# All six embedding tables loaded at the head of the DMA queue, ahead of the weights

## Chip, core and metric

One core of a Trainium2 chip runs the whole program. The metric is the device time of one execution in microseconds (us). The engines are called by short names: PE is TensorE, DVE is VectorE, ACT is ScalarE, POOL is GpSimd and SP is SyncE, the engine that issues nearly all transfers here.

## The reference, cut to what matters

A recommendation model on 2048 rows of 24 fields. Each field picks one of 1000 embedding rows of 32 numbers. A small gate per field scales them, all 276 pairs of fields go through a bilinear product, once with plain and once with gated embeddings, and a small network follows.

```
e = emb[x + OFFSETS]                          # 2048 x 24 x 32
z = e.mean(axis=2)
A = relu(relu(z @ se_w1.T) @ se_w2.T)
v = e * A[:, :, None]
p(t) = (einsum('bpe,pef->bpf', t[:, I], bl_W) + bl_b) * t[:, J]
h = bn_relu(concat(p(e), p(v)) @ w1 + b1)     # 64 wide
h = bn_relu(h @ w2 + b2)                      # 32 wide
out = sigmoid(h @ w3 + b3)
```

## The kernel before

**Tiling.** The batch is cut into four chunks of 512 rows (n = 0 to 3), the fields into six blocks of four (J = 0 to 5, so that four fields of 32 fill 128 partitions). For each chunk, PE makes 72 groups of products into PSUM tiles `Y` (L484), DVE adds the bias and multiplies by the partner field (L792), and PE contracts the result with the first layer's weights `mlpW` into `sums` (L498). The order of these steps, with the preparation of the next chunk's embeddings in between, is a list written out ahead (`steps`).

**Where the embeddings come from.** For chunks 1 to 3 POOL gathers the rows (L440), 288 gathers in all. For chunk 0 PE picks them instead: the 1000 rows of each field lie as 125 partitions of 8 rows in a table (`tables[J]`, 500 KB for the four fields of a block), DVE cuts the table in two steps into three bf16 parts (`cut_table`, L730 and L732), DVE makes a one-hot matrix of 2048 columns for each k of 8 (`hots`, L743, four slots), and PE multiplies (`pick_rows`, L552, 12 matmuls for each k). `hot_used` counts the one-hots that PE has used, 8 per block. What the one-hots are compared with are the indices spread over the partitions: PE does this in `spread_rows(u)` (L535), two for each block, one at k = 0 and one at k = 4 of the block before, and ACT takes the result in `take_spread(u)` (L605). Each of the two waits for the other: `spread_rows(u)` needs take u - 1.

**The weights.** `w_low` (1344 KB) is loaded into a part of `EV`. ACT casts it to float32r (`w_high`, in a part of `Q`, L662), DVE subtracts to get the low part (L747), and 16 transfers from SBUF to SBUF spread both into `pairW` (`spread_weights`, four pieces). `up` is treated in the same way (L664, L751). In ACT's program the two casts stand right before `take_spread(4)`, the first of block 2. The first multiplications of DVE need all four `pairW` pieces.

**The places.** Before the contraction starts, `mlpW` is free: its first quarter is loaded early, and the other three quarters hold three table slots and the two parts of two blocks in work. So tables 3, 4 and 5 wait until tables 0, 1 and 2 have been used, and pieces 1 to 3 of `mlpW` wait for all six.

**The queue of SP** before: `x`, tables 0 and 1, `w_low`, `up`, table 2, `gate_down`, `pair_bias`, `mlpW` piece 0, then for c = 0 to 3 table c + 3 (as far as there is one) and the four transfers of `spread_weights(c)`, then `mlpW` 1 to 3, the small vectors, and the transfers of the stacks (L385), which wait for the low part of a block (`lo_ready`).

**The stage between picks and products.** After the last pick, PE sums the gates' hidden layer (`gate_hidden`, L462), ACT and DVE turn it (L633 to L761), PE makes the gates (L471), DVE multiplies them in (`gate_blocks`, L767, three instructions), ACT takes the high part of block 0 (L652) and DVE the low part (`low`, L773); from these the stack is built, and PE's first product (L484) needs it.

Of the kernel before, what the change touches and what calls it, by code (L numbers as in the profile page):

```python
# [5 lines left out]
F32 = mybir.dt.float32  # L6
# [4 lines left out]
ALU = mybir.AluOpType  # L11
# [3 lines left out]
FIELDS_PER_BLOCK = 4  # L15
# [10 lines left out]
MLP_PIECES = 4  # L26
# [1 line left out]


PICK = 8  # L30
TABLE_SLOTS = 3
PART_SLOTS = 2
HOT_SLOTS = 4
SPREAD_SLOTS = 2
# [98 lines left out]
def build(nc, x, emb, pair_weights, mlp_weights, biases, down, up, vectors1, vectors2, second, third, out):  # L133
    B, F = x.shape
    rows, E = emb.shape
    vocab = (rows - 1) // F
    M1, M2 = second.shape[0] // 2, second.shape[1] // 2
    NB = F // FIELDS_PER_BLOCK
# [6 lines left out]
    NG = len(groups)  # L145
    NPAIR = NB // 2
# [46 lines left out]
    with ExitStack() as ctx:  # L193
# [6 lines left out]
        def sem(name):  # L200
            return ctx.enter_context(nc.semaphore(name))
# [35 lines left out]
        VP = vocab // PICK  # L237
        TABLE = FIELDS_PER_BLOCK * PICK * E
        HOT = FIELDS_PER_BLOCK * CB
        spare_mlp = mlpW[:].rearrange("p g a m -> p (g a m)")[0:VP, NG // MLP_PIECES * 2 * M1:]  # L240
        spare_hl = HL[:].rearrange("p j s k b -> p (j s k b)")
        spare_q = Q[:].rearrange("p k s b -> p (k s b)")[0:VP, WP:]
        tables = [spare_mlp[:, k * TABLE:(k + 1) * TABLE] for k in range(TABLE_SLOTS)]
        rests = [spare_mlp[:, (TABLE_SLOTS + k) * TABLE:(TABLE_SLOTS + k + 1) * TABLE] for k in range(PART_SLOTS)]
        lows_at = (TABLE_SLOTS + PART_SLOTS) * TABLE
        lows = [spare_mlp[:, lows_at + k * TABLE // 2:lows_at + (k + 1) * TABLE // 2].bitcast(BF16)
                for k in range(PART_SLOTS)]
        hots = [spare_hl[0:VP, k * HOT // 2:(k + 1) * HOT // 2].bitcast(BF16) for k in range(HOT_SLOTS)]
# [6 lines left out]
        def upper(words):  # L255

            return words.bitcast(BF16).rearrange("p (n two) -> p n two", two=2)[:, :, 1]
# [29 lines left out]
        x_in, base_done, idx_done = sem("x_in"), sem("base_done"), sem("idx_done")  # L287
        names_done, names_ready, x_floated, pick_ready = sem("names_done"), sem("names_ready"), sem("x_floated"), sem("pick_ready")
        x_rows_done, x_turned_ready = sem("x_rows_done"), sem("x_turned_ready")
        table_in = [sem(f"table_in{k}") for k in range(TABLE_SLOTS)]  # L290
        rest_done, parts_ready = sem("rest_done"), sem("parts_ready")
        spread_done, spread_ready = sem("spread_done"), sem("spread_ready")
        hot_ready, hot_used = sem("hot_ready"), sem("hot_used")
# [32 lines left out]
        @block.sync  # L326
        def _(sp):
            sp.dma_start(xs[:], x.rearrange("(t p) f -> p t f", p=PARTS)).then_inc(x_in, 16)

            def load_table(J):  # L330

                if J >= TABLE_SLOTS:
                    sp.wait_ge(hot_used, PICK * (J - TABLE_SLOTS + 1))
                first = J * FIELDS_PER_BLOCK * vocab
                sp.dma_start(tables[J % TABLE_SLOTS].rearrange("p (f k) -> p f k", f=FIELDS_PER_BLOCK),
                             emb[first:first + FIELDS_PER_BLOCK * vocab, :].rearrange(
                                 "(f p k) e -> p f (k e)", f=FIELDS_PER_BLOCK, p=VP)).then_inc(table_in[J % TABLE_SLOTS], 16)

            load_table(0)
            load_table(1)  # L340
            sp.dma_start(w_low, pair_weights).then_inc(w_in, 16)
            sp.dma_start(up_raw, up).then_inc(up_in, 16)
            load_table(2)
            sp.dma_start(gate_down[:].rearrange("p j r -> p (j r)"), down).then_inc(down_in, 16)
            sp.dma_start(pair_bias[:], biases).then_inc(bias_in, 16)

            def spread_weights(c):

                cols = slice(c * WP, (c + 1) * WP)
                sp.wait_ge(hi_w, 1)  # L350
                for q in (0, 1):
                    sp.dma_start(pairW[q * E:(q + 1) * E, cols].bitcast(F32),
                                 w_high[c * E:(c + 1) * E, :].bitcast(F32)).then_inc(pairW_in[c], 16)
                sp.wait_ge(lo_w, 1)
                for q in (2, 3):
                    sp.dma_start(pairW[q * E:(q + 1) * E, cols].bitcast(F32),
                                 w_low[c * E:(c + 1) * E, :]).then_inc(pairW_in[c], 16)

            def load_mlp(c):
                part = slice(mlp_groups[c].start, mlp_groups[c].stop)  # L360
                sp.dma_start(mlpW[:, part, :, :].rearrange("p g a m -> p (g a m)"),
                             mlp_weights[:, part.start * 2 * M1:part.stop * 2 * M1]).then_inc(mlpW_in[c], 16)

            load_mlp(0)
            for c in range(W_PIECES):
                if c + TABLE_SLOTS < NB:
                    load_table(c + TABLE_SLOTS)
                spread_weights(c)
            sp.wait_ge(hot_used, PICK * NB)
            for c in range(1, MLP_PIECES):  # L370
                load_mlp(c)
            sp.dma_start(vec1[:], vectors1).then_inc(vectors_in, 16)
            sp.dma_start(vec2[:], vectors2).then_inc(vectors_in, 16)
            sp.dma_start(w2s[:], second).then_inc(vectors_in, 16)
            sp.dma_start(w3s[:], third).then_inc(vectors_in, 16)

            def build_stack(i, n):
                I, r = i // 4, i % 4
                at, slot = field_at(i, n)
                sp.wait_ge(lo_ready, n * NB + I + 1)  # L380
                if at >= STACK_SLOTS:
                    before, its_chunk = field_before(i, n)
                    sp.wait_ge(y_done, its_chunk * NG + last_of_field[before] + 1)
                for q in range(4):
                    sp.dma_start(stack[q * E:(q + 1) * E, slot, :, :].bitcast(F32),  # L385
                                 HL[r * E:(r + 1) * E, I % 2, :, q % 2, :].bitcast(F32)).then_inc(stack_in[slot], 16)

            def swap(J, n):

                sp.wait_ge(lo_ready, n * NB + J + 1)  # L390
                if last_full_of_block[J] is not None:
                    sp.wait_ge(q_done, n * NG + last_full_of_block[J] + 1)
                where = ev_slot(J, n)
                sp.dma_start(EV[0:E, where, :, :], EV[3 * E:4 * E, where, :, :]).then_inc(swapped[J], 16)

            low_at = {J: g for g, J in SPLIT_AT.items()}

            for n in range(NCH):
                for i in users[0:4]:
                    build_stack(i, n)  # L400
                swap(0, n)
                for g in range(NG):
                    for i in users[4:]:
                        freed = last_of_field[users[users.index(i) - STACK_SLOTS]] + 1 if users.index(i) >= STACK_SLOTS else 0
                        if g == max(low_at[i // 4], freed):
                            build_stack(i, n)
                    for J in range(1, NB):
                        if g == max(low_at[J], last_full_of_block[J] + 1):
                            swap(J, n)

            sp.wait_ge(prob_done, 1)
            sp.dma_start(out.rearrange("(n b) -> n b", b=CB), probs).then_inc(stored, 16)
            sp.wait_ge(stored, 16)
# [33 lines left out]
        def _(pe):  # L447
# [91 lines left out]
            def pick_rows(J):  # L539
                slot = (J // 2) % 2  # L540
                pe.wait_ge(parts_ready, J + 1)
                if J == 4:
                    pe.wait_ge(en_ready, 1)
                parts = (upper(tables[J % TABLE_SLOTS]), upper(rests[J % PART_SLOTS]), lows[J % PART_SLOTS])
                for k in range(PICK):
                    if k % 4 == 0 and J + 1 < NB:
                        spread_rows(2 * (J + 1) + k // 4)
# [165 lines left out]
        def _(dve):  # L713
# [9 lines left out]

            def cut_table(J):

                dve.wait_ge(table_in[J % TABLE_SLOTS], 16 * (J // TABLE_SLOTS + 1))
                if J >= PART_SLOTS:
                    dve.wait_ge(hot_used, PICK * (J - PART_SLOTS + 1))
                table, rest = tables[J % TABLE_SLOTS], rests[J % PART_SLOTS]
                nc.vector.tensor_tensor(rest, table, upper(table), ALU.subtract).then_inc(rest_done, 1)  # L730
                dve.wait_ge(rest_done, J + 1)
                nc.vector.tensor_tensor(lows[J % PART_SLOTS], rest, upper(rest), ALU.subtract).then_inc(parts_ready, 1)  # L732

            cut_table(0)
            for J in range(NB):
# [9 lines left out]
                if J == 1:  # L745
                    dve.wait_ge(hi_w, 1)
                    nc.vector.tensor_tensor(w_low.bitcast(F32R), w_low, w_high.bitcast(F32), ALU.subtract).then_inc(lo_w, 1)  # L747
                    dve.wait_ge(hi_up, 1)
                    for q in (1, 3):
                        part = gate_up[q * E:(q + 1) * E, :]  # L750
                        nc.vector.tensor_tensor(part, up_raw[q * E:(q + 1) * E, :], part.bitcast(F32), ALU.subtract  # L751
                                                ).then_inc(up_ready, 1)

            def sum_hidden(n):
                dve.wait_ge(z_even, n + 1)
# [49 lines left out]

            sum_hidden(0)
            split_hidden(0)
            for k in range(NPAIR):
                gate_blocks(k, k, 0)
            low(0, 0)  # L810
            dve.wait_ge(bias_in, 16)
            for c, (n, kind, k) in enumerate(steps):
                if kind == "gates":
# [68 lines left out]
```

## Time and profile before

| | |
|---|---|
| median of 3 runs | 610.54 us (608.96 to 611.2) |
| the profiled execution | 606.23 us |
| its span in the trace | 604.2 us |
| mean granted clock of PE | 0.95 |
| busy PE / DVE / POOL / ACT | 88 / 77 / 48 / 12% |

The profile is of one execution. Times in its rows count from the start of the span. The difference between span and time lies outside what the trace records.

### The profile page before, as it was taken

What the parts mean: (1) busy time and instruction counts of PE and PEld (TensorE: products, weight loads), DVE (VectorE), ACT (ScalarE), POOL (GpSimd) and SP (SyncE); (2) the same over time, 40 slices, a digit from 0 to 9 for tenths busy, and PEclk for the clock granted to TensorE, in tenths of its full rate; (3) what the DMA queues carried; (4) which work ended last, traced back from release to release, by engine and by line L of the source; (5) the groups of instructions that cost most, each with busy time, mean ns of one, the idle gap of its engine ahead of it and who ended that gap; (6) DMA issues with size and microseconds to landing.
All of it is one profiled execution on the core that took longest, in us unless ns stands there. A gap on an engine that the chain in (4) does not pass through costs nothing. (4 is left out here: it accounts for less than half of the span.)

```text
span 604.2 us, 7082 instructions
## 1 busy us (share of the span) xinstructions
PE 533.2 (88%) x2578; PEld 227.4 (38%) x2578; DVE 466.4 (77%) x430; ACT 74.6 (12%) x83; POOL 291.6 (48%) x296
## 2 busy tenths in 40 slices
PE   4686464999999999999999799999997799999983
PEld 1232122444444444444444334344443344444430
DVE  4796345787887988878889687887888599898862
ACT  3411121101002011000002011000020100000014
POOL 5777772477777777777777755770000000000000
PEclk9977786999999999999999899999999799999996
DMA  6777857634425555444265444542651665236510
GB/s 162 187 169 148 156 195 196 158 80 102 128 63 142 138 145 138 100 104 129 59 144 140 115 110 102 126 101 70 141 128 30 148 140 113 63 86 149 128 28 1
DMA packets 47376, 71.93 MB, mean 119 GB/s; under 512 B 14131, under 2 KB 21739, under 8 KB 46191
## 3 DMA queue, kind: packets, MB, share of 16 engines
q1 hardware_dynamic: 38126, 66.76, 45.7%
q0 software_dynamic: 9216, 4.74, 4.3%
q8 instruction: 20, 0.33, 0.2%
q14 instruction: 14, 0.11, 0.1%
HBM read 14.56 MB, written 0.01 MB: 24 GB/s over the span
## 5 line engine op out<-in xcount | busy, mean ns | idle before, releaser
L792 DVE SCALAR_TENSOR_TENSOR Q<-Y,pair_bias,EV 128x1024 f32<-128x1024 f32 (+1 forms) x288 | 356.2, 1279 | 82.4 <-PE Y L484 53.2
L440 POOL DMA_INDIRECT nat<-in_emb,xs x288 | 290.1, 1007 | 112.1 <-issue 86.9
L498 PE MATMUL sums<-Q,mlpW 128*64 128x512 f32 x1152 | 271.6, 604 | 0.0
L484 PE MATMUL Y<-stack,pairW 128*128 128x512 f32 x672 | 191.8, 420 | 22.6 <-DMA stack<-HL 11.9
L484 PEld LDWEIGHTS Y<-stack,pairW 128*128 128x128 f32 x672 | 119.5, 192 | 128.7 <-issue 73.0
L498 PEld LDWEIGHTS sums<-Q,mlpW 128*64 128x64 f32 x1152 | 73.8, 137 | 145.7 <-issue 132.5
L552 PE MATMUL Y<-HL,mlpW 125*32 125x512 bf16 x576 | 42.9, 461 | 21.2 <-DVE HL L743 21.2
L652 ACT CAST HL<-EV 128x1024 fp32r<-128x1024 f32 x24 | 25.1, 1048 | 216.6 <-DMA stack<-HL 189.1
L552 PEld LDWEIGHTS Y<-HL,mlpW 125*32 125x32 bf16 x576 | 16.1, 113 | 47.1 <-DVE HL L743 29.9
L743 DVE TENSOR_SCALAR HL<-Q,H 125x2048 bf16<-125x2048 f16 x48 | 33.1, 751 | 0.9 <-PE Y L552 0.8
L773 DVE TENSOR_TENSOR HL<-EV,HL 128x1024 fp32r<-128x1024 f32 x24 | 29.2, 1215 | 0.0
L625 ACT COPY EV<-Y 128x1024 f32<-128x1024 f32 x12 | 12.2, 1014 | 130.7 <-PE Y L453 101.1
L730 DVE TENSOR_TENSOR mlpW<-mlpW 125x1024 f32<-125x1024 f32 x6 | 7.3, 1222 | 22.4 <-DMA mlpW<-in_emb 22.4
L605 ACT CAST Q<-Y 125x1024 f16<-125x1024 f32 x12 | 12.1, 1012 | 43.2 <-PE Y L535 43.2
L767 DVE SCALAR_TENSOR_TENSOR EV<-Y,EV 128x1024 f32<-128x1024 f32 x12 | 14.4, 1217 | 2.1 <-PE Y L471 2.1
L656 ACT ACTIVATE EV<-sums,vec 64x512 f32<-64x512 f32 x4 | 2.7, 685 | 101.0 <-PE sums L498 101.0
L471 PE MATMUL Y<-a_stack,gate_up 128*128 128x512 f32 x24 | 9.2, 486 | 5.5 <-DVE a_stack L761 4.9
L462 PE MATMUL sums<-EV,gate_down 128*3 128x512 f32 x48 | 12.3, 592 | 0.3 <-ACT EV L625 0.3
L535 PE MATMUL Y<-H 24*125 24x512 f16 x24 | 9.2, 467 | 3.6 <-DVE mlpW L732 1.8
L453 PE MATMUL Y<-ident,nat 128*128 128x128 f32 x72 | 9.4, 274 | 0.3 <-DVE Q L792 0.3
L453 PEld LDWEIGHTS Y<-ident,nat 128*128 128x128 f32 x72 | 8.3, 140 | 2.5 <-issue 0.8
L471 PEld LDWEIGHTS Y<-a_stack,gate_up 128*128 128x128 f32 x24 | 4.8, 222 | 10.6 <-issue 8.2
(50 smaller groups left out, 68.1 us busy)
## 6 DMA issues: line engine op xcount, KB each, us to landing
stack<-HL SPq DMA_DIRECT2D x368, 128.0 KB
nat<-in_emb,xs POOLq DMA_INDIRECT x288
mlpW<-in_mlp_weights SPq DMA_DIRECT2D x4, 1152.0 KB, 9.5
EV<-EV SPq DMA_DIRECT2D x24, 128.0 KB, 2.5
mlpW<-in_emb SPq DMA_DIRECT2D x6, 500.0 KB
pairW<-Q SPq DMA_DIRECT2D x8, 336.0 KB, 9.6
pairW<-EV SPq DMA_DIRECT2D x8, 336.0 KB, 14.9
EV<-in_pair_weights SPq DMA_DIRECT2D x1, 1344.0 KB, 15.9
```

The source lines that it names most:

```text
L440: nc.gpsimd.indirect_dma_start(nat[:, nat_slot(J, n), t, r * E:(r + 1) * E], None, emb, bass.IndirectOffsetOnAxis(ap=xs[:, n * TB + t, f:f ...
L453: mm = nc.tensor.transpose(Y[slot][:, J % 2, t * PARTS:(t + 1) * PARTS], nat[:, nat_slot(J, n), t, :], ident[:])
L462: mm = nc.tensor.matmul(to, gate_down[:, J, :], EV[:, ev_slot(J, n), 0, :], start=(k == 0), stop=(k == NPAIR - 1))
L471: mm = nc.tensor.matmul(Y[slot][:, J % 2, :], gate_up[:, J * PARTS:(J + 1) * PARTS], a_stack[:], start=True, stop=True)
L484: mm = nc.tensor.matmul(Y[slot][:, s, :], pairW[:, tile * PARTS:(tile + 1) * PARTS], stack[:, field_at(i, n)[1], s, :], start=(k == 0), st ...
L498: mm = nc.tensor.matmul(acc(n)[s * M1:(s + 1) * M1, :], mlpW[:, g, s, :], Q[:, where, s, :], start=(g == 0), stop=(g == NG - 1))
L552: mm = nc.tensor.matmul(Y[slot][r * E:(r + 1) * E, J % 2, :], part[:, at:at + E], hots[(J * PICK + k) % HOT_SLOTS][:, r * CB:(r + 1) * CB] ...
L652: nc.scalar.copy(HL[:, J % 2, :, 0, :], EV[:, ev_slot(J, n), :, :]).then_inc(hi_ready, 1)
L743: nc.vector.tensor_scalar(hots[at % HOT_SLOTS], spread_x[J % SPREAD_SLOTS], row_names[:, k:k + 1], None, ALU.is_equal).then_inc(hot_ready, 1)
L767: nc.vector.scalar_tensor_tensor(out=EV[:, first:first + 2, 1, :], in0=Y[slot][:], scalar=0.0, in1=EV[:, first:first + 2, 0, :], op0=ALU.m ...
L773: nc.vector.tensor_tensor(HL[:, J % 2, :, 1, :], EV[:, ev_slot(J, n), :, :], HL[:, J % 2, :, 0, :].bitcast(F32), ALU.subtract).then_inc(lo ...
L792: nc.vector.scalar_tensor_tensor(out=Q[part, at % Q_SLOTS, :, :], in0=Y[slot][part], scalar=pair_bias[part, g:g + 1], in1=EV[part, ev_slot ...
```

## The change

All six tables get slots of their own: 0 to 5 take the first 6144 columns of `mlpW`, the parts in work the other 3072. The six loads stand right behind `x` and wait for nothing; `w_low`, `up`, `gate_down` and `pair_bias` follow, then all sixteen transfers of `spread_weights`. The four pieces of `mlpW` come last, each waiting for the tables that it overwrites: piece 0 for three blocks (`hot_used` 24), piece 1 for five (40), pieces 2 and 3 for all (48). In DVE's program the two subtractions of `up` (L751) move behind the loop over the blocks, and `low(0, 0)` moves between the first and the second of the three `gate_blocks`.

```diff
-        spare_mlp = mlpW[:].rearrange("p g a m -> p (g a m)")[0:VP, NG // MLP_PIECES * 2 * M1:]
+        spare_mlp = mlpW[:].rearrange("p g a m -> p (g a m)")[0:VP]
...
-        tables = [spare_mlp[:, k * TABLE:(k + 1) * TABLE] for k in range(TABLE_SLOTS)]
+        tables = [spare_mlp[:, k * TABLE:(k + 1) * TABLE] for k in range(NB)]
...
             def load_table(J):
-                if J >= TABLE_SLOTS:
-                    sp.wait_ge(hot_used, PICK * (J - TABLE_SLOTS + 1))
...
-            load_table(0)
-            load_table(1)
+            for J in range(NB):
+                load_table(J)
             sp.dma_start(w_low, pair_weights).then_inc(w_in, 16)
             sp.dma_start(up_raw, up).then_inc(up_in, 16)
-            load_table(2)
             sp.dma_start(gate_down[:].rearrange("p j r -> p (j r)"), down).then_inc(down_in, 16)
             sp.dma_start(pair_bias[:], biases).then_inc(bias_in, 16)
...
-            load_mlp(0)
             for c in range(W_PIECES):
-                if c + TABLE_SLOTS < NB:
-                    load_table(c + TABLE_SLOTS)
                 spread_weights(c)
-            sp.wait_ge(hot_used, PICK * NB)
-            for c in range(1, MLP_PIECES):
+            for c in range(MLP_PIECES):
+                last = (mlp_groups[c].stop * 2 * M1 - 1) // TABLE
+                sp.wait_ge(hot_used, PICK * (last + 1 if last < NB else NB))
                 load_mlp(c)
...
                 if J == 1:
                     dve.wait_ge(hi_w, 1)
                     nc.vector.tensor_tensor(w_low.bitcast(F32R), w_low, w_high.bitcast(F32), ALU.subtract).then_inc(lo_w, 1)
-                    dve.wait_ge(hi_up, 1)
-                    for q in (1, 3):
...
+            dve.wait_ge(hi_up, 1)
+            for q in (1, 3):
...
             sum_hidden(0)
             split_hidden(0)
-            for k in range(NPAIR):
+            gate_blocks(0, 0, 0)
+            low(0, 0)
+            for k in range(1, NPAIR):
                 gate_blocks(k, k, 0)
-            low(0, 0)
```

## Rows read from the trace of the kernel before

**Rows 1.** The page: PE's busy line, and the granted clock in 40 slices.
```profile
PE 533.2 (88%) x2578; PEld 227.4 (38%) x2578; DVE 466.4 (77%) x430; ACT 74.6 (12%) x83; POOL 291.6 (48%) x296
PEclk9977786999999999999999899999999799999996
```

**Rows 2.** The page: the chain that ended last, shares of the span by line.
```profile
PE sums L498 11%; PE Y L484 7%; PE Y L589 1%; DMA stack<-HL 0%; PE Y L592 0%; SPq L385 0%; ACT HL L706 0%; DVE HL L773 0%; ACT HL L697 0%; DVE Q L792 0%; DVE stats L804 0%; DVE stats L838 0%; DVE H L799 0%; ACT EV L656 0%; ACT HL L701 0%
```

**Rows 3.** Waits of DVE, 0 to 100 us: total us, times, longest us.
```profile
DVE mlpW L730 <- DMA mlpW<-in_emb: 22.4, 5, 9.0
DVE EV L756 <- ACT EV L633: 4.5, 1, 4.5
```

**Rows 4.** Timeline of DVE, 8 to 102 us: start us, us, instructions, idle before.
```profile
8.98 1.23 DVE L730 TENSOR_TENSOR mlpW<-mlpW 125x1024 f32<-125x1024 f32 x1 [3.67 <-DMA mlpW<-in_emb]
...
16.25 1.23 DVE L730 TENSOR_TENSOR mlpW<-mlpW 125x1024 f32<-125x1024 f32 x1 [2.12 <-DMA mlpW<-in_emb]
...
27.28 1.23 DVE L730 TENSOR_TENSOR mlpW<-mlpW 125x1024 f32<-125x1024 f32 x1 [3.23 <-DMA mlpW<-in_emb]
...
35.32 1.93 DVE L751 TENSOR_TENSOR gate_up<-EV,gate_up 32x768 fp32r<-32x768 f32 x2
37.28 2.75 DVE L743 TENSOR_SCALAR HL<-Q,H 125x2048 bf16<-125x2048 f16 x4
...
52.19 1.23 DVE L730 TENSOR_TENSOR mlpW<-mlpW 125x1024 f32<-125x1024 f32 x1 [4.36 <-DMA mlpW<-in_emb]
...
69.98 1.23 DVE L730 TENSOR_TENSOR mlpW<-mlpW 125x1024 f32<-125x1024 f32 x1 [9.04 <-DMA mlpW<-in_emb]
...
75.99 4.89 DVE L743 TENSOR_SCALAR HL<-Q,H 125x2048 bf16<-125x2048 f16 x7 [0.21 <-PE Y L552]
...
90.84 3.49 DVE L767 SCALAR_TENSOR_TENSOR EV<-Y,EV 128x1024 f32<-128x1024 f32 x3 [1.38 <-PE Y L471]
94.24 1.22 DVE L773 TENSOR_TENSOR HL<-EV,HL 128x1024 fp32r<-128x1024 f32 x1
```

**Rows 5.** Timeline of ACT, 16 to 100 us.
```profile
19.53 2.46 ACT L662 CAST Q<-EV 128x2688 fp32r<-128x2688 f32 x1
...
22.89 1.01 ACT L605 CAST Q<-Y 125x1024 f16<-125x1024 f32 x1 [0.17 <-PE Y L535]
...
92.10 1.04 ACT L652 CAST HL<-EV 128x1024 fp32r<-128x1024 f32 x1 [4.07 <-DVE EV L767]
```

**Rows 6.** Timeline of SP's queue, 0 to 96 us: start and length of an issue.
```profile
3.62 4.16 SPq L341 DMA_DIRECT2D EV<-in_pair_weights  x1
```

**Rows 7.** The page: transfers by line, KB each, median us from issue to landing.
```profile
EV<-in_pair_weights SPq DMA_DIRECT2D x1, 1344.0 KB, 15.9
```

**Rows 8.** Packets, MB and engine share, 5 to 7.5; then windows (granted clock, DMA share, GB/s last).
```profile
q1 hardware_dynamic: 295, 0.30, 33.9%
...
5.00:7.50 2.50, 1.74 (x6) 0.43 (x4) 0.31 (x1) 0.57 (x1) 1.90 (x3) 1.00 0.36 122
8.50:15.00 6.50, 4.58 (x28) 1.48 (x32) 5.11 (x6) 2.12 (x3) 5.22 (x5) 1.00 1.02 252
...
56.00:67.00 11.00, 8.67 (x104) 3.04 (x92) 4.31 (x7) 2.94 (x3) 8.56 (x9) 0.86 1.06 183
84.00:94.00 10.00, 3.63 (x10) 1.84 (x6) 5.21 (x6) 3.50 (x5) 7.56 (x9) 0.66 0.95 365
```

**Rows 9.** Timeline of PE, 12 to 102 us.
```profile
11.52 1.11 PE L535 MATMUL Y<-H 24*125 24x512 f16 x2 [1.77 <-DVE mlpW L732]
...
30.49 5.08 PE L552 MATMUL Y<-HL,mlpW 125*32 125x512 bf16 x48 [4.36 <-DVE HL L743]
...
46.57 2.77 PE L552 MATMUL Y<-HL,mlpW 125*32 125x512 bf16 x48
...
82.41 1.03 PE L462 MATMUL sums<-EV,gate_down 128*3 128x512 f32 x4
...
100.02 2.48 PE L484 MATMUL Y<-stack,pairW 128*128 128x512 f32 x5 [7.50 <-issue]
```

More of the change, by code:

```diff
@@ L30 @@
 PICK = 8
-TABLE_SLOTS = 3
 PART_SLOTS = 2
@@ L239, in build @@
         HOT = FIELDS_PER_BLOCK * CB
-        spare_mlp = mlpW[:].rearrange("p g a m -> p (g a m)")[0:VP, NG // MLP_PIECES * 2 * M1:]
+        spare_mlp = mlpW[:].rearrange("p g a m -> p (g a m)")[0:VP]
         spare_hl = HL[:].rearrange("p j s k b -> p (j s k b)")
         spare_q = Q[:].rearrange("p k s b -> p (k s b)")[0:VP, WP:]
-        tables = [spare_mlp[:, k * TABLE:(k + 1) * TABLE] for k in range(TABLE_SLOTS)]
-        rests = [spare_mlp[:, (TABLE_SLOTS + k) * TABLE:(TABLE_SLOTS + k + 1) * TABLE] for k in range(PART_SLOTS)]
-        lows_at = (TABLE_SLOTS + PART_SLOTS) * TABLE
+        tables = [spare_mlp[:, k * TABLE:(k + 1) * TABLE] for k in range(NB)]
+        rests = [spare_mlp[:, (NB + k) * TABLE:(NB + k + 1) * TABLE] for k in range(PART_SLOTS)]
+        lows_at = (NB + PART_SLOTS) * TABLE
         lows = [spare_mlp[:, lows_at + k * TABLE // 2:lows_at + (k + 1) * TABLE // 2].bitcast(BF16)
@@ L289, in build @@
         x_rows_done, x_turned_ready = sem("x_rows_done"), sem("x_turned_ready")
-        table_in = [sem(f"table_in{k}") for k in range(TABLE_SLOTS)]
+        table_in = [sem(f"table_in{J}") for J in range(NB)]
         rest_done, parts_ready = sem("rest_done"), sem("parts_ready")
@@ L330, in load_table @@
             def load_table(J):
-                if J >= TABLE_SLOTS:
-                    sp.wait_ge(hot_used, PICK * (J - TABLE_SLOTS + 1))
                 first = J * FIELDS_PER_BLOCK * vocab
-                sp.dma_start(tables[J % TABLE_SLOTS].rearrange("p (f k) -> p f k", f=FIELDS_PER_BLOCK),
+                sp.dma_start(tables[J].rearrange("p (f k) -> p f k", f=FIELDS_PER_BLOCK),
                              emb[first:first + FIELDS_PER_BLOCK * vocab, :].rearrange(
-                                 "(f p k) e -> p f (k e)", f=FIELDS_PER_BLOCK, p=VP)).then_inc(table_in[J % TABLE_SLOTS], 16)
-            load_table(0)
-            load_table(1)
+                                 "(f p k) e -> p f (k e)", f=FIELDS_PER_BLOCK, p=VP)).then_inc(table_in[J], 16)
+            for J in range(NB):
+                load_table(J)
             sp.dma_start(w_low, pair_weights).then_inc(w_in, 16)
             sp.dma_start(up_raw, up).then_inc(up_in, 16)
-            load_table(2)
             sp.dma_start(gate_down[:].rearrange("p j r -> p (j r)"), down).then_inc(down_in, 16)
@@ L543, in pick_rows @@
                     pe.wait_ge(en_ready, 1)
-                parts = (upper(tables[J % TABLE_SLOTS]), upper(rests[J % PART_SLOTS]), lows[J % PART_SLOTS])
+                parts = (upper(tables[J]), upper(rests[J % PART_SLOTS]), lows[J % PART_SLOTS])
                 for k in range(PICK):
@@ L724, in cut_table @@
             def cut_table(J):
-                dve.wait_ge(table_in[J % TABLE_SLOTS], 16 * (J // TABLE_SLOTS + 1))
+                dve.wait_ge(table_in[J], 16)
                 if J >= PART_SLOTS:
                     dve.wait_ge(hot_used, PICK * (J - PART_SLOTS + 1))
-                table, rest = tables[J % TABLE_SLOTS], rests[J % PART_SLOTS]
+                table, rest = tables[J], rests[J % PART_SLOTS]
                 nc.vector.tensor_tensor(rest, table, upper(table), ALU.subtract).then_inc(rest_done, 1)
@@ L747, in _ @@
                     nc.vector.tensor_tensor(w_low.bitcast(F32R), w_low, w_high.bitcast(F32), ALU.subtract).then_inc(lo_w, 1)
-                    dve.wait_ge(hi_up, 1)
-                    for q in (1, 3):
-                        part = gate_up[q * E:(q + 1) * E, :]
-                        nc.vector.tensor_tensor(part, up_raw[q * E:(q + 1) * E, :], part.bitcast(F32), ALU.subtract
-                                                ).then_inc(up_ready, 1)
+            dve.wait_ge(hi_up, 1)
+            for q in (1, 3):
+                part = gate_up[q * E:(q + 1) * E, :]
+                nc.vector.tensor_tensor(part, up_raw[q * E:(q + 1) * E, :], part.bitcast(F32), ALU.subtract
+                                        ).then_inc(up_ready, 1)
             def sum_hidden(n):
```

## The prediction

> **What bounds the kernel now.** I read the busy shares first. TensorE (PE) is busy 88% of the span [rows 1], and the chain that ended last consists mostly of PE's own two matmul lines, L498 and L484 [rows 2]. From the first product at 100.02 us on [rows 9] the kernel is a PE-paced loop which the change does not touch, so whatever the change wins or loses must come from the stretch before it and moves the loop as a whole. I therefore read only that stretch.
>
> Next, the waits of VectorE (DVE) in the first 100 us: 22.4 us, in five waits, are `cut_table` waiting for an embedding table [rows 3]. The DVE timeline shows their places: 2.12 us before the second table, 4.36 before the fifth and 9.04 before the sixth [rows 4]. In between DVE is nearly always busy, and PE runs out of one-hots whenever it waits. So the table stage is bound by arriving tables. It ends when PE has done its last pick: T = 82.6 us, beside `gate_hidden` at 82.41 [rows 9]; the last one-hot ends at 80.88 [rows 4].
>
> Last, the queue. One transfer of 1344 KB (`w_low`) is issued at 3.62 and lands 15.9 us later, at 19.5 [rows 6, 7]. ScalarE (ACT) casts it at 19.53, then `up`, and only then takes the spread row number 4 at 22.89 [rows 5]. That fixed order of ACT matters below.
>
> **A table's price.** Between 5 and 7.5 us the queue carries only tables: 295 packets in 2.5 us, keeping 33.9% of the 16 DMA engines busy, which is 5.4 engines' worth [rows 8]. Ten engines have nothing to do while tables go. That is 118 packets per us, so a 500-packet table takes 4.24 us; with the packet of 1024 bytes I use 4.34. When a big transfer runs beside it, a table takes longer: the second table landed by 16.25, 7.27 us after the first at 8.98 [rows 4]. These are the bounds of a table: 4.3 alone, 7.3 in company.
>
> The Trainium skill bears on this (DMA: Bandwidth & Descriptors, section "Why a DMA increments its semaphore by 16 and not by 1"): a transfer uses the largest number of engines, up to 16, that divides the slowest dimension, which for 125 rows is 5. The row's 5.4 agrees with it. That rule speaks against the change: six tables ahead of the weights occupy the same five engines, and weights spread over all sixteen wait there.
>
> **The change part by part.**
>
> *Tables 2 to 5 at the head.* SP's waits for a free slot go, and they no longer queue behind weight transfers. DVE's waits for tables 2, 4 and 5 (3.23, 4.36 and 9.04) disappear, if the tables are in by then.
>
> *`w_low` behind six tables.* This is the cost. Before, `w_low` was accepted 1.2 us before the first table landed (its issue runs 3.62 to 7.78) [rows 6] and landed 19.5 - 8.98 = 10.5 us after that table. Now it has the same place relative to the fifth table, with the sixth beside it as the second was. The fifth lands at 8.98 + 4 x 4.34 = 26.3, so `w_low` lands at W = 26.3 + 10.5 = 36.9, say 37. With every table at 7.3 it would be W = 48.7. I take 37, because between the first table's landing and `w_low`'s acceptance nothing else than gathers is in the queues, as in the 5 to 7.5 row.
>
> *What waits for W.* ACT stands in front of `take_spread(4)`; PE needs its result for `spread_rows(5)` in the middle of block 1; DVE needs `take_spread(5)` for block 2's one-hots. From the rows: the cast of `w_low` to the take is 22.89 - 19.53 = 3.4 us, the take 1.0 [rows 5], PE's spread 1.1 at the low clock [rows 9], the next take 1.0: DVE's block 2 starts at W + 6.6 = 43.6. Before it started at 37.28 [rows 4]. So this point is 6.3 us late. The table stage turns from several small waits into one long one, in block 1. The subtraction L747 that makes the low weights stands in this wait as well: from the end of the cast at W + 2.5 it has 4.1 us, and the cast of the same size took 2.5 [rows 5].
>
> *From block 2 to T.* Before, from 37.28 to the last one-hot at 80.88: 43.6 us, of which 13.4 wait for tables [rows 4]; 30.2 are left, 29.3 of work (16 + 16 one-hots at 0.69 = 22, three cuts at 2.45 = 7.3) and 0.8 of small holds. On top, PE restarts at the low clock: 48 matmuls took 5.08 against 2.77 [rows 9], and only four one-hots can be ahead of it, which I price at 0.7 more. Then 1.7 from last one-hot to T (82.6 - 80.88). T = W + 6.6 + 30.2 + 0.7 + 1.7 = W + 39.2 = 76.2, which is 6.4 us earlier.
>
> *`up` moved behind the loop.* The two instructions of L751 (1.93 us) stood before block 2; there they would now also be in the shadow of the wait. At their new place DVE is idle 4.5 us before L756 [rows 3], so they cost nothing; without that cover 1.9.
>
> *`low(0, 0)` between the gates.* Before, the three L767 ran 90.84 to 94.33 and the low part followed, 94.24 to 95.46; the high part it needs was ready at 93.14 [rows 4, 5]. Now it starts at 93.2: 1.1 us earlier. The stack's transfers wait for it, and PE's first product for them. The other two gates end 1.2 + 1.1 us later than before, near 96.7 in old time, well before the product at 98.9. Gain 1.1.
>
> *Weights behind.* The sixteen `pairW` pieces of 336 KB are issued from W + 2.5. At the 183 GB/s of 56 to 67 us [rows 8] their 5.5 MB need 30 us and end near 70. The first two mlp pieces (1152 KB each at the 365 GB/s of 84 to 94) add 6.5, and end near T. The last two wait for the last pick and land near T + 7, ahead of the stack's transfers at T + 11.8; before, three of them had to. Cost 0; uncovered it would be some 6. Piece 0 of `mlpW` is needed only at the first contraction.
>
> Sum: -6.4 - 1.1 = -7.5 us. The profiled execution took 606.23 (span 604.2), so it would take 598.7; in proportion the median of 610.54 becomes 603.0.
>
> **The rivals.**
>
> 1. *The five engines are slower than 4.3 us a table (slower than before).* For: with all engines busy the chip moved 252 GB/s at a share of 1.02 [rows 8], 15.4 GB/s an engine against about 21 in the table row; every table that shared its time took longer. Against: no big transfer is beside tables 1 to 4 now. At 6.1 us a table (5.4 engines at 15.4) W = 44 and nearly all is lost: -0.5. At 7.3, T = 87.9 and the sum is +5.3 - 1.1 = +4.2, median 614.8. It decides from W = 44.5 on. Chance 0.13.
>
> 2. *PE's clock falls again in DVE's cuts.* The granted clock was 0.50 after each long table wait. For: the granted clock of before dips in every slice that has a table wait [rows 1], and a cut leaves PE about 1.5 us without one-hots in 8. Against: the picks at 46.57, three blocks in, ran at their full 2.77 [rows 9]. Each low stretch costs 5.08 - 2.77 = 2.3, two of them 4.6: sum -2.9, median 607.6. Chance 0.13.
>
> 3. *The tail of weights is late.* If `pairW` runs a tenth slower than 183 GB/s and the mlp pieces follow at T + 4 or later, the stack's transfers stand behind them and 3 us are given back: sum -4.5, median 606. Chance 0.09.
>
> 4. *The tables do not share five engines but spread.* Then 4.4 MB at 252 GB/s puts W at 22, T near 62: sum about -21, median 589. The share of 33.9% is against it. Chance 0.03.
>
> **How the numbers follow.** My forecast has 0.62. A difference of 0.5%, 3.05 us, is about what a measurement of this kernel can tell from none. The forecast is faster by that as long as W stays below 41.5. Faster: 0.57 from the forecast, half of rival 2, two thirds of rival 3 and rival 4: 0.7. Slower: rival 1's upper half and something unseen: 0.13. The rest, 0.17, is within 0.5%. The range: the low end is W at 35 and PE losing nothing on the low clock, -10.5, or 600; the high end must hold rivals 2 and 3 and the middle of rival 1, about no gain, 611. The forecast's own range is 600 to 606.
>
> **What would show it.** Right: DVE has no wait for a table past the second; ACT has one wait of about 17 us ending at `w_low`'s cast near 37; PE and DVE stand still together in block 1 until about 42; block 2's one-hots start at 43.6; `gate_hidden` for the last pair at about 76; the low part 1.0 after its high part, between the gates; first product near 92.5. Wrong: the cast of `w_low` after 41.5, low granted clock between 50 and 76, or mlp pieces landing after the stack's first issue.

## The result: 599.9 us against 609.8, and the profile after

The changed kernel took 599.89 us in the median of four runs (598.4 to 601.61), the kernel before 609.75 (608.24 to 611.2): a ratio of 0.984, interval 0.980 to 0.988. The forecast was 603.0, with a range from 600 to 611, so the time lies 0.1 us under the range; that is less than the four runs differ among themselves. The direction came as forecast, and so did the waits; the gain is 9.9 us where 7.5 was the sum. Ratios and intervals here and below are taken over the fast runs of a kernel alone, medians over all of its runs.

The profiled execution of the changed kernel took 599.77 us, its span is 597.6. First the timeline of DVE in the table stage, which answers to [rows 4]; line numbers have moved up by 3 to 5.

```profile
8.98 1.25 DVE L725 TENSOR_TENSOR mlpW<-mlpW 125x1024 f32<-125x1024 f32 x1 [4.17 <-DMA mlpW<-in_emb]
...
24.36 2.84 DVE L738 TENSOR_SCALAR HL<-Q,H 125x2048 bf16<-125x2048 f16 x4
40.10 2.96 DVE L742 TENSOR_TENSOR EV<-EV,Q 128x2688 fp32r<-128x2688 f32 x1 [12.89 <-ACT Q L657]
44.40 0.75 DVE L738 TENSOR_SCALAR HL<-Q,H 125x2048 bf16<-125x2048 f16 x1 [1.34 <-PE Y L547]
...
66.19 8.15 DVE L738 TENSOR_SCALAR HL<-Q,H 125x2048 bf16<-125x2048 f16 x12
74.38 1.93 DVE L746 TENSOR_TENSOR gate_up<-EV,gate_up 32x768 fp32r<-32x768 f32 x2
79.14 0.69 DVE L751 TENSOR_TENSOR EV<-sums,EV 3x512 f32<-3x512 f32 x1 [2.83 <-ACT EV L628]
...
86.93 1.23 DVE L768 TENSOR_TENSOR HL<-EV,HL 128x1024 fp32r<-128x1024 f32 x1 [1.11 <-ACT HL L647]
88.07 2.35 DVE L762 SCALAR_TENSOR_TENSOR EV<-Y,EV 128x1024 f32<-128x1024 f32 x2
```

After the first table no cut waits for a table any more; before there were four more such waits. In their place is one wait of 12.89 us, whose end is ACT's cast. The subtraction of `up` lies in DVE's idle time at 74.38, and the low part runs between the gates at 86.93. ACT shows what the cast itself waited for, 19.12 us for `w_low` [rows 5]:

```profile
37.63 2.43 ACT L657 CAST Q<-EV 128x2688 fp32r<-128x2688 f32 x1 [19.12 <-DMA EV<-in_pair_weights]
```

and PE stands in the middle of block 1 (timeline of PE, [rows 9]), then picks without a pause longer than 1.1 us until the second pair's `gate_hidden` at 75.99. Of the three `gate_hidden` this is the one that PE starts as the last picks run out, so it marks the end of the table stage; the last pair's follows at 77.46.

```profile
20.79 2.77 PE L547 MATMUL Y<-HL,mlpW 125*32 125x512 bf16 x48
41.76 1.11 PE L530 MATMUL Y<-H 24*125 24x512 f16 x2 [18.19 <-ACT Q L600]
42.80 4.56 PE L547 MATMUL Y<-HL,mlpW 125*32 125x512 bf16 x48
...
75.99 1.03 PE L457 MATMUL sums<-EV,gate_down 128*3 128x512 f32 x4
...
93.45 4.78 PE L479 MATMUL Y<-stack,pairW 128*128 128x512 f32 x10 [7.18 <-issue]
```

The first product comes at 93.45 instead of 100.02, and the span is 6.6 us shorter: behind this point nothing is won or lost (504.2 us to the end in both). The queue of SP tells the order, and the windows the load of the DMA engines (last three columns: granted clock, DMA share, GB/s) [rows 6, 8]:

```profile
1.26 19.75 SPq L332 DMA_DIRECT2D mlpW<-in_emb  x6
21.06 4.12 SPq L338 DMA_DIRECT2D EV<-in_pair_weights  x1
```
```profile
15.00:25.00 10.00, 8.57 (x128) 3.07 (x120) 9.93 (x13) 1.01 (x1) 7.56 (x9) 1.00 0.40 131
...
60.00:70.00 10.00, 9.79 (x148) 3.45 (x148) 9.96 (x14) 2.95 (x3) 7.72 (x8) 1.00 1.01 207
...
80.00:84.00 4.00, 0.64 (x2) 0.57 (x3) 1.37 (x2) 1.74 (x3) 3.08 (x4) 0.57 0.97 387
84.00:90.00 6.00, 2.26 (x6) 1.25 (x4) 4.30 (x4) 1.99 (x2) 4.78 (x5) 0.50 0.19 37
```

Tables alone again run at a share of 0.40, gathers included. Later the engines are nearly full until 84 us, 4 us before the stack's transfers start at 88.2. The small vectors, the last of the weights, land somewhat later than that: where a profile of this kernel shows it, at 85.6 (c2, issued at 79.23 and 6.4 us under way, stack at 87.33) and at 86.2 (c6, 78.93 and 7.3, stack at 87.46), so the margin is then 1.3 to 1.7 us.

### The profile page after: what moved, and what is told of

Its sections match the earlier page's. It is cut to its first block and busy times, and to the rows that moved or that the text cites. A ratio compares the mean times of both kernels' runs of the same rounds, so it can differ in the third digit from the quotient of the medians.

```text
span 597.6 us, 7082 instructions
## 1 busy us (share of the span) xinstructions
PE 527.8 (88%) x2578; PEld 225.0 (38%) x2578; DVE 466.5 (78%) x430; ACT 74.5 (12%) x83; POOL 287.7 (48%) x296
## 5 line engine op out<-in xcount | busy, mean ns | idle before, releaser
L435 POOL DMA_INDIRECT nat<-in_emb,xs x288 | 286.2, 994 | 108.6 <-issue 86.9
L479 PE MATMUL Y<-stack,pairW 128*128 128x512 f32 x672 | 192.0, 420 | 22.0 <-DMA stack<-HL 11.8
L547 PE MATMUL Y<-HL,mlpW 125*32 125x512 bf16 x576 | 37.2, 409 | 2.3 <-DVE HL L738 1.5
L547 PEld LDWEIGHTS Y<-HL,mlpW 125*32 125x32 bf16 x576 | 13.7, 102 | 25.7 <-DVE HL L738 11.7
L530 PEld LDWEIGHTS Y<-H 24*125 24x125 f16 x24 | 2.6, 152 | 28.8 <-ACT Q L600 20.6
L742 DVE TENSOR_TENSOR EV<-EV,Q 128x2688 fp32r<-128x2688 f32 x1 | 3.0, 2959 | 12.9 <-ACT Q L657 12.9
```

The costliest lines, as they stand in the source:

```text
L435: nc.gpsimd.indirect_dma_start(nat[:, nat_slot(J, n), t, r * E:(r + 1) * E], None, emb, bass.IndirectOffsetOnAxis(ap=xs[:, n * TB + t, f:f ...
L479: mm = nc.tensor.matmul(Y[slot][:, s, :], pairW[:, tile * PARTS:(tile + 1) * PARTS], stack[:, field_at(i, n)[1], s, :], start=(k == 0), st ...
L530: mm = nc.tensor.matmul(Y[2][0:VP, k, :], field_pick[:, f:f + 1].to_broadcast([F, VP]), x_turned, start=True, stop=True)
L547: mm = nc.tensor.matmul(Y[slot][r * E:(r + 1) * E, J % 2, :], part[:, at:at + E], hots[(J * PICK + k) % HOT_SLOTS][:, r * CB:(r + 1) * CB] ...
```

## Experiments

### Both kernels again: how much does one profile say?

The two profiled executions differ by 6.5 us, the medians by 9.9. Three more profiles were taken of each kernel, without an edit, one of each with timing.

> The kernel before once more, unchanged, for the scale: its first profiled execution took 606.23 us where its timed runs lay at 608.2 to 611.2. If the span of 604.2 was a lucky execution, this profile shows a span of 606 to 608 and the extra time lies in the table stage, whose end was 82.6 (theory A). If the profile stands at 604 again and only timed runs are longer, the difference lies outside the span (theory B).

> The changed kernel once more, unchanged. From the two profiles the table stage ends 6.2 us earlier and the first product 6.6 earlier; so the profile gives a ratio of 0.989, the first timing gave 0.984. Theory A (the profiled execution of before was short by some 3 us): ratio 0.984 again. Theory B (the first timing was high by chance): 0.989, 603 us.

> The kernel before, one more profiled execution. The end of its table stage (the second gate_hidden) stood at 82.4 in the profile that the forecast used and at 84.2 and 84.7 in two later ones that share this stage. Theory (82.4 was at the short end): 83.5 to 85, first product 101 to 103. Rival (the stage scatters evenly around 83): as often below 83 as above.

> The kernel before, a fourth profiled execution, for its scatter. Theory: the second gate_hidden at 83.5 to 85 us and the first product at 101 to 103. Rival: below 83, as in the profile that the forecast used.

> The changed kernel, one more profiled execution. Its stage ended at 76.0 and 75.3 (76.1 with the low part put back). Theory (one long wait is less exposed than four short ones): 75 to 76.5, so a scatter of under 1 us.

> The changed kernel, a fourth profiled execution, for its scatter. Theory: the second gate_hidden at 75 to 76.5 us and the first product at 92.5 to 93.5. Rival: it scatters by 2 us like the kernel before.

Measured, the two profiles shown so far named first in each column:

| us | before, four executions | changed, four executions |
|---|---|---|
| second `gate_hidden` | 82.41, 84.23, 84.02, 86.67 | 75.99, 75.33, 75.46, 75.44 |
| first product | 100.02, 101.85, 101.62, 104.27 | 93.45, 92.58, 92.57, 92.60 |
| span | 604.2, 606.2, 606.6, 608.8 | 597.6, 599.5, 596.5, 595.5 |

The kernel before against itself gave a ratio of 1.0006 (0.998 to 1.003), the changed kernel 0.984 (0.981 to 0.988) once more. Theory A holds. The execution on which the forecast was built ended its table stage earlier than the three others. In the mean the stage ends at 84.3 before and 75.6 after, the first product comes at 101.9 and 92.8, and the spans are 606.5 and 597.3: 8.8, 9.1 and 9.2 us. The changed stage scatters by 0.7 us, the old one by 4.3; a fifth profile that shares the old stage (e5, below) has it end at 84.7. This is how the longest of them (c4) looks in the timeline of PE:

```profile
57.58 5.31 PE L552 MATMUL Y<-HL,mlpW 125*32 125x512 bf16 x48 [6.25 <-DVE HL L743]
...
77.22 9.62 PE L552 MATMUL Y<-HL,mlpW 125*32 125x512 bf16 x144 [9.23 <-DVE HL L743]
86.67 1.03 PE L462 MATMUL sums<-EV,gate_down 128*3 128x512 f32 x4
```

Its cuts waited 25.8 us for tables where [rows 3] have 22.4, and the picks behind a wait ran longer, 5.31 us for 48 where the same half block took 4.57 in the first profile. The delay grows along the stage: this execution is 1.2 us late at its first cut, 2.2 at the fifth and 4.0 at the sixth (74.02 against 69.98). The other two are different: c1 and c3 are 0.7 and 0.9 us late at the sixth cut, and 1.2 and 0.8 more come from the last 144 picks, which took 10.57 and 10.15 us instead of 9.39. So both the tables' landing and the slow picks behind a wait vary. That it is the number of waits which makes the old stage scatter more fits this, but no run tests it. The changed kernel's spans still spread over 4 us although its first products agree within 0.9, so that part arises later, in the loop; which execution gets it was not looked into.

### The tables' five engines: each table in two transfers

```diff
-                sp.dma_start(tables[J]...
+                for part in (slice(0, 112), slice(112, VP)):
+                    sp.dma_start(tables[J][part]...
...
-                dve.wait_ge(table_in[J], 16)
+                dve.wait_ge(table_in[J], 32)
```

> The changed kernel with each table loaded in two transfers, 112 rows and 13 rows, and the order of the queue as changed. Theory (tables use only five of the sixteen DMA engines because of their 125 rows): the share of the DMA engines in the table stretch rises from 0.34 to over 0.8, six tables take 13 to 15 us instead of 25, w_low lands at about 23 to 25 instead of 38, the picks end at 62 to 65 and the first product comes at 79 to 82: 586 to 588 us. Rival (the table rate is that of 1 KB packets from HBM, whatever the number of engines): w_low at 38, 600 us.

Ratio to before 0.959 (0.957 to 0.962), 583.9 us. `w_low` is cast at 22.55, the second `gate_hidden` is at 60.14, the first product at 77.39 (timelines of ACT and PE):

```profile
22.55 2.43 ACT L658 CAST Q<-EV 128x2688 fp32r<-128x2688 f32 x1 [5.04 <-DMA EV<-in_pair_weights]
```
```profile
60.14 1.03 PE L458 MATMUL sums<-EV,gate_down 128*3 128x512 f32 x4
...
77.39 6.34 PE L480 MATMUL Y<-stack,pairW 128*128 128x512 f32 x12 [7.15 <-issue]
```

Of the next two lines the first is the queue's part of 5 to 7.5 us in this run, to be held against the first of [rows 8]: packets, MB, share. The second is the window of 8.5 to 15.

```profile
q1 hardware_dynamic: 620, 0.60, 109.2%
...
8.50:15.00 6.50, 5.31 (x40) 1.61 (x42) 5.74 (x7) 2.02 (x2) 5.28 (x5) 1.00 1.13 244
```

620 packets instead of 295, and a share of 1.09 instead of 0.34 (the changed kernel has the same 295 and 33.9% as the kernel before, and 0.45 and 130 GB/s from 8.5 to 15): the rows were the limit, not the packets of 1 KB. By the Trainium skill (DMA: Bandwidth & Descriptors, section "Why a DMA increments its semaphore by 16 and not by 1") 112 rows use 16 engines and 13 rows 13, where 125 use 5; the two shares, 1.09 and 0.34, agree with it. The rival of the expectation falls. Each step came earlier than the expectation had it, which was too cautious: picks to 62 to 65, product at 79 to 82, 586 to 588 us. The run also makes the condition of the prediction's rival 4 true, with W at 22.55 and the table stage's end near 60.3 where that rival had 22 and 62.

### Where the weights stand in the queue

```diff
-            for J in range(NB):
+            load_table(0)
+            load_table(1)
+            sp.dma_start(w_low, pair_weights).then_inc(w_in, 16)
+            sp.dma_start(up_raw, up).then_inc(up_in, 16)
+            for J in range(2, NB):
                 load_table(J)
-            sp.dma_start(w_low, pair_weights).then_inc(w_in, 16)
-            sp.dma_start(up_raw, up).then_inc(up_in, 16)
```

> The changed kernel with w_low and up issued behind tables 0 and 1, ahead of tables 2 to 5; all else as changed. Theory (the stage is set by the cast of w_low, which waits behind five engines' worth of tables): the cast starts at 19.5 again, DVE waits only for table 2 (27.3), the picks end near 67 to 69 instead of 76. Then the weights decide: pairW pieces queue behind tables on the same five engines until about 71, the mlp pieces end near 84, and the first product comes at 87 to 90 instead of 93.5: 594 to 597 us. Rival (the cast is only one of several equal bounds): picks end no earlier than 74, 599 us.

Ratio 0.982 (0.979 to 0.984), 596.8 us. The cast came at 20.34, near the 19.5 expected, but the second `gate_hidden` only at 73.28, near the rival's 74, and the first product at 90.73. The reason is another wait: PE needs `gate_down`, 9 KB, behind the first pair of blocks, and that was still behind all tables. Timeline of PE:

```profile
29.12 4.43 PE L549 MATMUL Y<-HL,mlpW 125*32 125x512 bf16 x48 [2.11 <-DVE HL L740]
43.44 1.11 PE L532 MATMUL Y<-H 24*125 24x512 f16 x2 [9.88 <-DMA gate_down<-in_down]
```

So in the next kernel `gate_down` and `pair_bias` also stand ahead of tables 2 to 5.

> w_low, up, gate_down and pair_bias all behind tables 0 and 1, ahead of tables 2 to 5. The earlier run with only w_low and up there stood 9.9 us waiting for gate_down behind the tables, which I had not seen. Without it: picks end at 65 to 68 instead of 74.5. Then the tail of weights: if pairW and mlp pieces end late, the stack's transfers stand behind them and the first product comes at 86 or later (594 to 596 us); if not, at 83 to 85 (590 to 592).

Ratio 0.989 (0.986 to 0.991), 601.4 us: if anything a little longer than the changed kernel (the intervals overlap), and longer than either outcome I had expected. The second `gate_hidden` did come at 63.87, 12 us before the changed kernel's, and that without the wait for `gate_down`, so this wait was what held e1. But the first product came at 93.96. In the timelines of ACT and PE:

```profile
92.67 1.04 ACT L649 CAST HL<-EV 128x1024 fp32r<-128x1024 f32 x1 [18.07 <-DMA w3s<-in_third]
```
```profile
93.96 4.66 PE L481 MATMUL Y<-stack,pairW 128*128 128x512 f32 x10 [19.99 <-issue]
```

The vectors, which are last of the weights, landed at 92.6, and the stack's transfers, issued from 75.89, stood in the same queue. Its DMA windows are full or nearly so throughout (40 to 80 us: shares 1.02, 1.02, 1.04, 0.99; 80 to 90: 0.92):

```profile
70.00:80.00 10.00, 2.90 (x6) 1.84 (x6) 5.61 (x6) 1.04 (x1) 7.86 (x8) 0.51 0.99 323
80.00:90.00 10.00, 0.00 (x0) 0.00 (x0) 0.00 (x0) 0.00 (x0) 7.56 (x9) 0.50 0.92 188
```

That is rival 3 of the prediction, at a price of 12.8 us (the product would follow the stack's start by 5.3) instead of 3. The changed kernel stays clear of this bound by only 1.3 to 1.7 us, by the landings given above. The weights of e1, with the same bytes, were in some 6 us earlier, at 86.4. Up to 80 us the two are level: from 29 us on SP's queue moved 10.5 MB in e1 and 10.7 in e8. But from 75.89 on the stack's transfers, 2 MB in all, run beside the last weights of e8, while e1 issues them only at 85.47. So a part of the 12.8 us is probably the stack's transfers holding up the weights that they stand with; no run tests this.

Both changes together, tables in two transfers and `w_low` and `up` third:

> Both: tables in two transfers, and w_low behind tables 0 and 1. No engine should wait for a transfer after the first tables; DVE's own work sets the end of the picks, near 58 to 61, first product 75 to 78: 582 to 585 us. If the weights' transfers become the bound instead (5.5 MB of pairW pieces and four mlp pieces in the same queue), the picks end as early but the product comes later than 80.

Ratio 0.958 (0.955 to 0.961), 582.2 us; cast at 17.93, second `gate_hidden` at 58.45, first product at 75.72. Against two transfers alone that is only 1.7 us, in the timing as at the first product, and less than the intervals part. In both runs DVE waits for no table but the first (2.3 and 1.9 us). What the third place of `w_low` takes away is ACT's wait of 5.04 us for it, and most of that lay beside work of DVE; with both changes DVE's own work sets the stage.

### The low part between the gates

The edit of e4 against the changed kernel; e5 makes the opposite one on the kernel before.

```diff
-            gate_blocks(0, 0, 0)
-            low(0, 0)
-            for k in range(1, NPAIR):
+            for k in range(NPAIR):
                 gate_blocks(k, k, 0)
+            low(0, 0)
```

> The changed kernel with low(0, 0) put back behind the three gate multiplications. By the forecast's step it costs 1.1 us: about 601 where the changed kernel has 600. By the traces, in which the stack's transfers started 7.3 us earlier but the first product only 6.6, a part of it is lost to the slower landing of the first stack beside POOL's gathers, which still run then: 0.4 to 0.7.

> The kernel before with low(0, 0) moved between the gates and nothing else. First product 1.1 us earlier at 98.9, ratio 0.998. If the stack's landing depends on what else moves, 0.4 to 1.1; POOL's gathers have ended by then in this kernel, so the full 1.1 is expected.

Alone on the kernel before (e5) the ratio is 0.996 (0.993 to 0.999). That is 2.4 us, more than this move can be worth, while the median of all twelve runs, 608.56, lies no lower than the 608.31 of the kernel before: the timing does not carry so small a step, the profiles have to. From the second `gate_hidden` to the first product it takes 16.55 us where the kernel before takes 17.6. Undone in the changed kernel (e4), the ratio is 0.9865 (0.983 to 0.990), not distinct from the changed kernel's by timing; but there the same distance is 18.32 against 17.1 to 17.5. The lines of PE, first e5, then e4:

```profile
84.71 1.03 PE L462 MATMUL sums<-EV,gate_down 128*3 128x512 f32 x4
...
101.26 6.35 PE L484 MATMUL Y<-stack,pairW 128*128 128x512 f32 x12 [6.45 <-issue]
```
```profile
76.07 1.03 PE L457 MATMUL sums<-EV,gate_down 128*3 128x512 f32 x4
...
94.39 5.88 PE L479 MATMUL Y<-stack,pairW 128*128 128x512 f32 x12 [8.22 <-issue]
```

So the move is worth about 1.1 us in both (0.9 to 1.2 by e4), as forecast, and something else costs the changed kernel 0.7 in the same place: from the start of the stack's transfers to the first product it takes 5.1 to 5.3 us, e4 included, against 4.53 before.

The next run holds back POOL's fourth block of gathers, 16 of them, until the first product is made:

```diff
+                    if m == -1:
+                        pool.wait_ge(y_done, 1)
```

> The changed kernel, with POOL holding its fourth block of gathers (16 of them) until the first product is made, so that no gather runs while the first stack is transferred. Between the start of the stack's transfers and the first product lie 4.53 us in every profile of the kernel before, 5.26 in every one of the changed kernel. Theory (gathers that are still running slow the first stack down): 4.53 here. Rival (it comes from the order of SP's queue): 5.26 still. POOL has time to catch up, so nothing is lost later; about 0.7 us faster than the changed kernel, below what the timing can tell.

The stack starts at 87.94 and the product comes at 92.46, 4.52 later:

```profile
92.46 6.34 PE L481 MATMUL Y<-stack,pairW 128*128 128x512 f32 x12 [6.43 <-issue]
```

The theory holds: in the changed kernel POOL's first 64 gathers run until 90 us, the stack now starts within them, and they slow it by 0.6 to 0.7. (The best version below holds them too and has 4.54.) The ratio is 0.985 (0.982 to 0.988), no difference to the changed kernel by timing.

### The subtractions of `up`

```diff
                 if J == 1:
...
+                    dve.wait_ge(hi_up, 1)
+                    for q in (1, 3):
...
-            dve.wait_ge(hi_up, 1)
-            for q in (1, 3):
```

> The changed kernel with the two subtractions of up back in the loop behind the one of w_low. Forecast's step: they cost nothing at the new place and would lie in the shadow of the long wait at the old one. From the changed kernel's profile they would run from 43.0 to 45.0 while the first one-hot of block 2 starts at 44.4: 0 to 0.6 us, hidden by PE's own lag. Rival: DVE is on the path and it costs 1.9.

Ratio 0.986 (0.983 to 0.989), 600.8 us, no difference to be measured. From the cast of `w_low` to the second `gate_hidden` the profile has 38.3 us, the changed kernel 38.4, 37.8, 38.0 and 36.7 in its four. Block 2's one-hots start 7.4 us after the cast instead of 6.8, within the 0.6 expected. So the move is worth nothing that can be measured: the old place lies nearly whole in the new wait's shadow.

### The best version

Tables in two transfers, all early weights behind tables 0 and 1 and ahead of the others, POOL's fourth block of gathers held.

> Tables in two transfers each, w_low, up, gate_down and pair_bias behind tables 0 and 1, and POOL's fourth block of gathers held. Against the run with both (first product 75.7, 582 us): 0.7 from the gathers, gate_down no longer behind tables: 0 since nothing waited for it there. First product at 75, 581.5 us.

Ratio 0.956 (0.954 to 0.959), 581.7 us, against 582.2 for the run with both: the interval does not part them. First product at 75.42, as expected.

## Why the prediction was right in its mechanism and short in its size

*A table's price.* Forecast 4.34 us alone; the six took 20 us of issue and `w_low` was cast at 37.63 (37.5 to 38.7 in four executions), forecast 37. Near enough, 0.5 to 1.7 late. A slip stands in it: a table is 500 packets of 1024 bytes, so the packet count gives the 4.24, and 4.34 counts the 2.4% twice; without it W would have been 36.5. That the rows cause the price was shown by the split.

*What waits for W.* DVE's block 2 at 44.40, forecast 43.6, so W + 6.8 for W + 6.6. Right.

*From W to T.* I had 39.2; up to the end of the last pick it was 38.7 here and 36.9 to 38.1 in the other three: 0.5 to 2.3 too dear. PE came back from the low clock after half a block and lost nothing more. Part of the difference is the last piece: from the last one-hot to T I took 1.7 from the profile before, and three of the four executions have 0.9.

*The end of the table stage: the step that failed.* The prediction said T = 82.6 before and 76.2 after, "which is 6.4 us earlier", and then scaled that to the median in proportion. 76.2 was good (76.35 in the profiled execution, 75.5 to 75.6 in the others), partly by luck, as W came late and the way from W to T was shorter. The difference was good too for the pair of executions profiled first, 6.4 us by their second `gate_hidden`. But the 82.6 was one execution, whose second `gate_hidden` stood at 82.41; in the mean of four it stands at 84.3, and it reached 86.7. The term was mis-sized by 2.4: 8.8 instead of 6.4, of which 1.9 is the stage before and 0.4 the stage after. A sign was in the table ahead of the prediction: the profiled execution at 606.23 lay below every timed run (608.96 to 611.2). Not all of that gap was the profile's, since 23 later runs of the same kernel have a median of 608.31 and a lowest of 605.59. But the 2.1 us to that median lie, for the most part, in the very stage that the change removes, while scaling in proportion treats them as spread over the whole span. The low end of the range was made from W and the clock alone and did not hold this; by its own terms (W at 35, 0.7 less) it is -10.2 and not -10.5, so 600.3.

*Low part between the gates.* Forecast 1.1, worth about 1.1 by e4 and e5. But net of POOL's gathers 0.4: the forecast didn't ask what the earlier stack would run into.

*`up`.* Nothing that can be measured, as forecast.

*Weights behind.* No cost, as forecast: the engines ran empty at 84, near T + 8, forecast T + 7. The vectors behind them landed at T + 10 to T + 11, which left 1.3 to 1.7 us to the stack's start at T + 11.8.

Sum with the measured terms: 8.8 + 1.1 - 0.7 = 9.2, which is the difference of the mean spans. The two timings have 9.9 and 8.7. From the forecast to the result: 603.0 less 2.4 for the mis-sized term, plus 0.7 for the gathers, less 0.8 because the kernel before was timed at 609.75 in the end and not at 610.54, makes 600.5, against 599.89 measured. What is left, 0.6, is inside the scatter of four runs, and on which side of 600 the median fell was chance.

*The rivals.* Rival 1 and rival 4 fell with the cast at 37.6. Rival 2 fell: from 50 to 80 us every window of 5 us shows a granted clock of 1.00, cuts or not. Rival 3 didn't occur, but e8 shows that it is real and dearer than I had it: with the picks 12 us earlier it takes all of that. The chance of 0.7 for faster rested mostly on W and on the table waits, and both held. Of the signs named ahead, the third pair's `gate_hidden` at about 76 was in truth the second's, ACT's wait was 19 us instead of 17, and the others came.

## What to carry to other kernels

Where the profiled execution is shorter or longer than every timed run, find out in which stage executions differ before a difference is taken against it; a change that removes a stage which scatters gains the mean of that stage, not the one that was profiled. Before a set of transfers goes to the head of a queue, look at how many DMA engines it keeps busy, by share and packets in a window where it is alone: a dimension of 125 rows made six loads take some 26 us of the queue (an estimate, six times 4.3), and cutting it into 112 and 13 gave more (0.984 to 0.959, 15 us) than the whole reordering (9 to 10). And follow each queue to its end: when one wait is taken away, the next transfer behind it, be it 9 KB, may be the new one.

## What was not expected of the hardware

The last of POOL's gathers, of 16 KB each and on POOL's own queue, lengthened the way from the start of a stack's 128 KB transfers to the first product by 0.6 to 0.7 us in each of five profiles, and holding them back took it away. And the kernel before, with four waits for competing transfers, spread by 4.3 us at the end of this stage; with one long wait, by 0.7, in four executions each. What makes the difference was not tested.
